# Expert layers' front: projection and statistics two quarters ahead, residual added by VectorE, four-step slots

## The diff under test

Projection and statistics of a quarter now run two quarters ahead of its gates on every engine; the projection of the first two quarters comes first. The matmul against the identity and ScalarE's copy are gone; VectorE adds the residual as it reads the projection from PSUM. The slot arithmetic has four dependent steps in place of six and one tensor fewer of each kind; the token number is written once by GpSimd. ScalarE's table is loaded in the attention stage and no longer in `moe`. The rows of experts 0 and 1 are loaded by a load each.

```diff
@@ attend, scalar
+            act.preload_act_table_set("natural_log_exp_and_others")
@@ moe
+        def loads_before(e):
+            return e if e < 2 else e // 2 + 1
@@ sync
-            for e in range(0, E_, 2):
+            for e in (0, 1, *range(2, E_, 2)):
+                more = 1 if e < 2 else 2
                 if e:
-                    sp.wait_ge(d_loaded, e // 2 * 16)
+                    sp.wait_ge(d_loaded, 16 * loads_before(e))
...
@@ gpsimd
+            nc.gpsimd.tensor_copy(rows[:, :, D], c.token[:]).then_inc(made, 1)
@@ vector
-            def statistics(chunks):
-                for ch in chunks:
+            def statistics(q):
+                for ch in chunks_of(q):
+                    tiles = slice(ch * TC, (ch + 1) * TC)
+                    dve.wait_ge(a_out_in_psum, ch + 1)
+                    nc.vector.tensor_tensor(x[:, tiles, :], psY[ch % 2][:].rearrange("p (i d) -> p i d", d=D),
+                                            c.X[:, tiles, :], ALU.add).then_inc(x_ready, 1)
                     dve.wait_ge(x_ready, ch + 1)
                     for j in range(ch * TC, (ch + 1) * TC):
                         nc.vector.bn_stats(st[:, j:j + 1, :], x[:, j:j + 1, :]).then_inc(stats, 1)
...
-                nc.vector.tensor_scalar(valid, loc1, float(CAP), None, ALU.is_le)
-                steps.then(nc.vector.tensor_scalar(first_slot, rank[:, tiles], -float(CAP),
-                                                   float(first_row + E_ * CAP - 1), ALU.mult, ALU.add))
-                steps.then(nc.vector.tensor_tensor(slot, first_slot, loc1, ALU.add))
-                steps.then(nc.vector.tensor_tensor(slot, slot, c.trash[:, tiles], ALU.subtract))
-                steps.then(nc.vector.tensor_tensor(slot, slot, valid, ALU.mult))
-                steps.then(nc.vector.tensor_tensor(dest, slot, c.trash[:, tiles], ALU.add))
+                steps.then(nc.vector.scalar_tensor_tensor(out=slot, in0=rank[:, tiles], scalar=-float(CAP), in1=loc1,
+                                                          op0=ALU.mult, op1=ALU.add))
+                steps.then(nc.vector.scalar_tensor_tensor(out=slot, in0=slot, scalar=float(first_row + E_ * CAP - 1),
+                                                          in1=c.trash[:, tiles], op0=ALU.add, op1=ALU.subtract))
+                steps.then(nc.vector.scalar_tensor_tensor(out=dest, in0=loc1, scalar=float(CAP), in1=slot,
+                                                          op0=ALU.is_le, op1=ALU.mult))
+                steps.then(nc.vector.tensor_tensor(dest, dest, c.trash[:, tiles], ALU.add))
                 nc.vector.tensor_copy(slot_i[:, tiles], dest).then_inc(slots_ready, 1)
-                nc.vector.tensor_copy(rows[:, tiles, D], c.token[:, tiles])
...
-            statistics(chunks_of(0))
+            statistics(0)
             deviations(0)
             normalise(0)
-            choose(0)
-            statistics(chunks_of(1)[:1])
-            assign(0)
-            statistics(chunks_of(1)[1:])
+            statistics(1)
             deviations(1)
-            normalise(1)
-            for q in range(1, QUARTERS):
+            for q in range(QUARTERS):
                 choose(q)
                 if q + 1 < QUARTERS:
-                    statistics(chunks_of(q + 1))
-                    deviations(q + 1)
                     normalise(q + 1)
                 assign(q)
+                if q + 2 < QUARTERS:
+                    statistics(q + 2)
+                    deviations(q + 2)
@@ scalar
-            act.preload_act_table_set("natural_log_exp_and_others")
...
+            for q in range(2):
+                for ch in chunks_of(q):
+                    copy_source(ch)
             invert_deviations(0)
             for q in range(QUARTERS):
...
                 for ch in chunks_of(q):
                     copy_tokens(ch)
                 if q + 1 < QUARTERS:
-                    copy_x(chunks_of(q + 1)[0])
+                    invert_deviations(q + 1)
+                if q + 2 < QUARTERS:
+                    for ch in chunks_of(q + 2):
+                        copy_source(ch)
                 copy_totals(q)
...
@@ tensor
+            project(0)
+            project(1)
...
             for q in range(QUARTERS):
...
                 for ch in chunks_of(q):
                     turn_tokens(ch)
                 for ch in chunks_of(q):
                     gate(ch)
-                if q + 1 < QUARTERS:
-                    add_to_x(chunks_of(q + 1)[0])
+                if q + 2 < QUARTERS:
+                    project(q + 2)
                 count(q)
-                if q + 1 < QUARTERS:
-                    add_to_x(chunks_of(q + 1)[1])
```

More of the change, by code:

```diff
@@ L833, in moe @@
         place = sb("place", [P, J, E_])
-        small = sb("small", [P, 6, J])
+        small = sb("small", [P, 4, J])
         slot_i = sb("slot_i", [P, J], i32)
@@ L853, in moe @@
         wg_loaded, made, filled = sem("wg_loaded"), sem("made"), sem("filled")
-        a_in_psum, aT_copied, x_in_psum, x_ready = (sem(n) for n in ("a_in_psum", "aT_copied", "x_in_psum", "x_ready"))
+        a_in_psum, aT_copied, a_out_in_psum, x_ready = (
+            sem(n) for n in ("a_in_psum", "aT_copied", "a_out_in_psum", "x_ready"))
         stats, steps_done = sem("stats"), sem("steps")
@@ L893, in _ @@
             sp.wait_ge(scattered, 16 * J)
-            for e in range(0, E_, 2):
+            for e in (0, 1, *range(2, E_, 2)):
+                more = 1 if e < 2 else 2
                 if e:
-                    sp.wait_ge(d_loaded, e // 2 * 16)
-                sp.dma_start(d_sb[:, e * S2:(e + 2) * S2, :],
-                             dispatched[first_row + e * CAP:first_row + (e + 2) * CAP, :]
+                    sp.wait_ge(d_loaded, 16 * loads_before(e))
+                sp.dma_start(d_sb[:, e * S2:(e + more) * S2, :],
+                             dispatched[first_row + e * CAP:first_row + (e + more) * CAP, :]
                              .rearrange("(s p) w -> p s w", p=P)).then_inc(d_loaded, 16)
@@ L903, in _ @@
             nc.gpsimd.memset(onehot[:, 0, :], 0.0).then_inc(made, 1)
+            nc.gpsimd.tensor_copy(rows[:, :, D], c.token[:]).then_inc(made, 1)
             for step in polar_ident:
                 nc.gpsimd.tensor_scalar(polar_ident[step][:], c.ident[:], step[0], None, ALU.mult).then_inc(polar_made, 1)
+            pool.wait_ge(made, 2)
             for q in range(QUARTERS):
@@ L977, in assign @@
                 steps.then(nc.vector.tensor_tensor(place[:, tiles], place[:, tiles], mine, ALU.mult))
-                loc1, valid, first_slot, slot, dest, total = (small[:, k, tiles] for k in range(6))
+                loc1, slot, dest, total = (small[:, k, tiles] for k in range(4))
                 steps.then(nc.vector.tensor_reduce(loc1, place[:, tiles], axis=AX.X, op=ALU.add))
-                nc.vector.tensor_scalar(valid, loc1, float(CAP), None, ALU.is_le)
-                steps.then(nc.vector.tensor_scalar(first_slot, rank[:, tiles], -float(CAP),
-                                                   float(first_row + E_ * CAP - 1), ALU.mult, ALU.add))
-                steps.then(nc.vector.tensor_tensor(slot, first_slot, loc1, ALU.add))
-                steps.then(nc.vector.tensor_tensor(slot, slot, c.trash[:, tiles], ALU.subtract))
-                steps.then(nc.vector.tensor_tensor(slot, slot, valid, ALU.mult))
-                steps.then(nc.vector.tensor_tensor(dest, slot, c.trash[:, tiles], ALU.add))
+                steps.then(nc.vector.scalar_tensor_tensor(out=slot, in0=rank[:, tiles], scalar=-float(CAP), in1=loc1,
[5 more added lines that the diff above has]
+                steps.then(nc.vector.tensor_tensor(dest, dest, c.trash[:, tiles], ALU.add))
                 nc.vector.tensor_copy(slot_i[:, tiles], dest).then_inc(slots_ready, 1)
-                nc.vector.tensor_copy(rows[:, tiles, D], c.token[:, tiles])
                 dve.wait_ge(exp_done, q + 1)
@@ L1024, in _ @@
                 u = e % 2
-                dve.wait_ge(d_loaded, (e // 2 + 1) * 16)
+                dve.wait_ge(d_loaded, 16 * loads_before(e) + 16)
                 if e >= 2:
@@ L1048, in copy_source @@
                 if ch >= 2:
-                    act.wait_ge(x_in_psum, ch - 1)
+                    act.wait_ge(a_out_in_psum, ch - 1)
                 nc.scalar.activation(aT[ch % 2][:], psT[ch % 2], ACT.Copy).then_inc(aT_copied, 1)
[L1052 to L1055, removed]
             def copy_tokens(ch):
@@ L1075, in copy_totals @@
                 nc.scalar.activation(work[:, quarter(q)], expd[:, quarter(q)], ACT.Exp).then_inc(exp_done, 1)
[L1077 to L1080, removed]
+            for q in range(2):
+                for ch in chunks_of(q):
+                    copy_source(ch)
             invert_deviations(0)
             for q in range(QUARTERS):
-                if q + 1 < QUARTERS:
-                    for ch in chunks_of(q + 1):
-                        copy_source(ch)
```

(42 more changed lines are left out.)

## The program it belongs to

```python
def _L0_ffn_ref(x, Wg, w1, w2):          # 16 experts, 128 -> 512 -> 128
    xr = x.reshape(-1, d)
    C = (S + E - 1) // E                 # 256 slots of an expert
    gate = jax.nn.softmax(xr @ Wg, axis=-1)
    idx = jnp.argmax(gate, axis=1)
    gates_s = jnp.take_along_axis(gate, idx[:, None], axis=1)[:, 0]
    onehot = jax.nn.one_hot(idx, E, dtype=jnp.int32)
    loc = jnp.sum((jnp.cumsum(onehot, axis=0) - 1) * onehot, axis=1)
    valid = loc < C
    loc_pad = jnp.minimum(loc, C)
    dispatched = jnp.zeros((E, C + 1, d), dtype=x.dtype).at[idx, loc_pad].set(xr)[:, :C]
    h = jax.nn.relu(jnp.einsum('ecm,emf->ecf', dispatched, w1))
    expert_out = jnp.einsum('ecf,efm->ecm', h, w2)
    gathered = expert_out[idx, jnp.minimum(loc, C - 1)]
    return (gathered * (gates_s * valid.astype(x.dtype))[:, None]).reshape(x.shape)
...
x = x + attention(_layernorm(x)); x = x + _L0_ffn_ref(_layernorm(x), Wg, w1, w2)
x = x + scan(_layernorm(x));      x = x + _L0_ffn_ref(_layernorm(x), Wg, w1, w2)
```

## The kernel as it stood

| | |
|---|---|
| median of three runs | 1823.49 us (1823.19 to 1824.54) |
| the profiled execution / its span | 1823.79 / 1821.7 us |
| first instructions of the second `moe` | 1647.04 us |
| GpSimd's first scatter, first `moe` | starts 935.01 us |
| GpSimd's last scatter, first `moe` | starts 995.74 us |
| third quarter's first scatter, second `moe` | starts 1714.40 us, after 8.07 us idle |
| VectorE, last reciprocal of `assign` of quarters 0 / 1 / 2 / 3, second `moe` | starts 1671.53 / 1695.50 / 1713.39 / 1721.72 us |
| VectorE: statistics of a chunk; `deviations`; `normalise` of a quarter | 0.87; about 1.05; 2.14 us |
| VectorE: `choose` of a quarter; `assign` of quarter 0 (1668.47 to 1671.74) | 1.78; 3.27 us |
| TensorE: turning normalised tokens; gate of a quarter | 2.14; 3.46 us |
| ScalarE: `copy_x` of a chunk | 0.60 us |

### Its profile

The page is one execution under the profiler, slowest core; times in us unless marked ns, Lnnn a source line. Parts: engine busy times, 40 slices in busy tenths (PEclk is TensorE's granted clock), DMA queues, the critical chain, the costliest instruction groups (busy, mean ns, idle before and its releaser), DMA issues. The chain is left out here.

```text
span 1821.7 us, 42526 instructions
## 1 busy us (share of the span) xinstructions
PE 1575.4 (86%) x13858; PEld 1033.3 (57%) x13858; DVE 1376.2 (76%) x2621; ACT 968.4 (53%) x2349; POOL 606.0 (33%) x414
## 2 busy tenths in 40 slices
PE   4499998999999999999973975899999999996476
PEld 3233333333333333333373865899999999986466
DVE  6799998998998999899343324688888888884422
ACT  4168787887887878787720322244444444442111
POOL 4600000000000000000015330988888888852434
PEclk9689999999999999999975997999999999996689
DMA  3320111100010011110062303011111222216240
GB/s 108 105 68 27 31 32 33 32 20 30 31 32 27 24 31 32 33 32 23 9 196 93 101 24 98 18 53 46 46 46 46 46 46 46 46 23 185 82 121 26
DMA packets 89446, 97.81 MB, mean 54 GB/s; under 512 B 12525, under 2 KB 74090, under 8 KB 89265
## 3 DMA queue, kind: packets, MB, share of 16 engines
q1 hardware_dynamic: 84144, 83.27, 16.1%
q0 software_dynamic: 5120, 12.26, 1.9%
HBM read 40.91 MB, written 31.85 MB: 40 GB/s over the span
## 5 line engine op out<-in xcount | busy, mean ns | idle before, releaser
L599 DVE TENSOR_REDUCE chunk_max<-ps_max 128x1 f32<-128x512 f32 (+3 forms) x1280 | 695.2, 605 | 64.2 <-PE ps_max L694 54.3
L645 ACT ACTIVATE probs<-ps_s 128x512 f32<-128x512 f32 (+3 forms) x1280 | 607.0, 534 | 174.9 <-PE ps_s L686 147.3
L1495 POOL TENSOR_TENSOR lane_products<-L,q 128x1024 f32<-128x1024 f32 x176 | 411.7, 2375 | 120.0 <-POOLq L1301 48.4
L667 PE MATMUL ps_s<-Qs,Ks 50*128 50x512 bf16 (+3 forms) x1280 | 377.4, 354 | 31.8 <-issue 12.8
L677 PE MATMUL ps_max<-Ks,Qs 48*128 48x512 bf16 (+3 forms) x1280 | 386.4, 361 | 13.8 <-POOL Vp L535 10.2
L740 PE MATMUL ps_o<-probs,Vp 128*32 128x512 f32 (+3 forms) x2560 | 344.0, 563 | 3.3 <-ACT probs L645 0.4
L667 PEld LDWEIGHTS ps_s<-Qs,Ks 50*128 50x128 bf16 x1280 | 113.8, 93 | 384.8 <-DVE chunk_max L599 325.3
L563 POOL COPY Vp<-V 128x128 f32 (+1 forms) x32 | 9.5, 299 | 739.7 <-PE ps_o L740 739.7
L1548 DVE TENSOR_TENSOR weighted<-exp_scores,psV_s 128x2048 f32<-128x2048 f32 x88 | 197.0, 2280 | 0.0
L1641 PE MATMUL psZT<-ident,weighted 128*128 128x128 f32 x1408 | 165.7, 273 | 1.8 <-DVE weighted L1548 1.8
L1641 PEld LDWEIGHTS psZT<-ident,weighted 128*128 128x128 f32 x1408 | 156.4, 140 | 2.0 <-DVE weighted L1548 2.0
(11 more groups left out here) (217 smaller groups left out, 2250.5 us busy)
## 6 DMA issues: line engine op xcount, KB each, us to landing
m_w<-in_L_ffn_w_dram SPq DMA_DIRECT2D x24, 512.0 KB, 6.9
dispatched<-blank SPq DMA_DIRECT2D x32, 258.0 KB, 3.0
m_d<-dispatched SPq DMA_DIRECT2D x16, 516.0 KB
L<-q SPq DMA_DIRECT2D x16, 448.0 KB
Qs<-q_parts SPq DMA_DIRECT2D x192, 32.0 KB
Ks<-k_parts SPq DMA_DIRECT2D x192, 32.0 KB
L<-q SPq DMA_DIRECT2D x20, 192.0 KB
L<-q SPq DMA_DIRECT2D x28, 128.0 KB
```

What stands on the lines that cost most here:

```text
L599: nc.vector.tensor_reduce(out, scores[:, 0:w], axis=AX.X, op=ALU.max).then_inc(max_reduced, 1)
L645: nc.scalar.activation(dst, ps_s[(k + r) % R][:, q0:], ACT.Exp, scale=SCALE).then_inc(exp_done, 1)
L667: last = nc.tensor.matmul(ps_s[(k + r) % R][:, q0:], K[r][rows, kt * P:(kt + 1) * P], Q[r][rows, g * QW + q0:(g + 1) * QW], start=True, st ...
L1495: return nc.gpsimd.tensor_tensor(out[:, l].rearrange("p (j m) d -> p j m d", m=LA), c.L[ch][:, :, l * LW:(l + 1) * LW].unsqueeze(2).broadc ...
```

## Forecast, written ahead of the run

GpSimd's scatters, starved by VectorE's late slots, were taken to bound each expert layer's front; 2 x (20 us of front less 2.2 for split loads) = 35.6 us gained, so 1788 us, between 1780 and 1799.

## Timing with the edit

The edit saved 1.6% of the run time.

With the change the kernel takes 1794.49 us (median of four, 1791.20 to 1796.62) against 1823.80 us before (median of four, 1823.19 to 1824.54): the ratio is 0.9836, with a 95% interval of 0.9824 to 0.9848. The profiled execution took 1792.63 us, its span 1790.9 us, 30.8 us less than before.

The account below looks back on a forecast made before the run.

Parts of the forecast that it names:

- Less waiting of GpSimd: In both expert layers GpSimd waits for VectorE's late slots; the four waits between quarters, some 43 us, were to nearly vanish.
- GpSimd bounds the front, 1.27 us a scatter: Each expert layer's front ends at GpSimd's last scatter; 0.96 us each plus 0.30 to the next, 40.5 us for 32.
- GpSimd waits 1 to 2 us once before quarter 1 and hardly later: Waits left between quarters in each expert layer after the change, sized at 1.5 us a layer.
- VectorE's own work for a quarter: Additions, statistics, deviations, normalising, choosing and assigning: near 10.7 us, 12 with the counts' wait, against GpSimd's 10.1.
- The first scatter stays where it is: Start of each layer's scatters: cheaper projection wins 1 to 1.5 us, offset by added work before the first assignment.
- Loading the rows of experts 0 and 1 in two loads, one behind the other, costs 2.2 us a layer: After the last scatter: two serial loads of 258 KB at 3.0 us replace 3.8 us, delaying the first expert's matmuls.
- VectorE no longer waits for a quarter's whole chain: In the front, VectorE's slots were to be freed from waiting for each quarter's projection, statistics and gate.
- 2 x 20 us of front: Gain up to the last scatter in both layers: 43/2 us of waits less 1.5, about 20 us a layer.

## Afterwards

### Why the prediction was right, and where it was off

The main cause of the measured 29.3 us: in each expert layer GpSimd's 32 scatters end the front, and GpSimd now starves less between the quarters. Its waits there fell from 21.3 and 21.4 us to 5.3 and 5.2 us, in the two layers together 32.2 us. Both parts of the change do this, the order in which projection and statistics run ahead and the residual moved to VectorE: each alone gives about half. Less waiting of GpSimd was the prediction's mechanism, and the time, 1794.5 us, lies in its range of 1780 to 1799, though 6.5 us above the 1788 named as likeliest.

- **GpSimd bounds the front, 1.27 us a scatter: right.** First to last scatter fell from 60.8 to 44.8 us; 31 steps of 1.27 are 39.4, and 5.3 of waits is the rest.
- **"GpSimd waits 1 to 2 us once before quarter 1 and hardly later": the term that failed.** It was sized at 1.5 us a layer and measured 5.3 and 5.2. VectorE's own work for a quarter was sized rightly, 10.7 us forecast and 10.8 measured with the scatters held back, against 10.1 us in which GpSimd scatters a quarter. But VectorE has this work before the slots of quarter 2 as well as before those of quarter 1, so the forecast's own figures gave 0.6 us there, which it left out; 0.8 and 0.7 us came. Before quarter 1 it is 2.5 and 4.0 us: the counts of quarter 1 stand on TensorE behind the projection of quarter 3, and VectorE waited 2.21 and 3.46 us for them where about 1.3 was allowed. Putting the counts first cut GpSimd's wait there to 0.2 and 0.6 us. Before quarter 3 it is 2.0 and 0.5 us, where VectorE stood still 5.56 and 3.99 us for the gate. With all scatters held back until the last slots were ready, that wait of VectorE was 1.42 us. So late signals of TensorE (the semaphore updates that release the engines waiting for it) beside the scatters, which a sum of busy times does not hold, are part of what is left. They also set what other orders are worth: with the counts first the kernel took 1804.5 us, 9 to 10 slower, with a wait of GpSimd of 14 us a layer before quarter 2, and the late signals behind it were gone when the scatters were held back.
- **"The first scatter stays where it is": a small miss.** It came 2.35 and 1.61 us sooner after the layer's start. With the residual moved to VectorE alone, in the old order, it came 3.1 and 2.6 us sooner; so the cheaper residual is enough for this, and the changed kernel keeps all but about 1 us of it. This miss and the one before it go against each other: 3.8 us a layer more of waiting than forecast, 2.0 us less (on average) up to the first scatter. Without that luck the time would have come some 4 us later.
- **Loading the rows of experts 0 and 1 in two loads, one behind the other, costs 2.2 us a layer: the sign right, the size near.** From the load's issue to the layer's end the traces show 2.8 and 1.3 us more than before; with the loads paired again the stretch was back (86.5 us against 89.1 split and 86.3 before, in the first layer). The two serial loads took 2.6 us and 2.6 to 2.9 us, not 3.0 each. Only the later start of the first expert's matmuls, 1.0 us a layer, is the same in all traces; the kernel with the counts first has the split too, and its stretch in the first layer was 86.6 us. The kernel's time with paired loads, 1793.0 us, does not stand clear of the changed kernel's 1794.5.
- **"VectorE no longer waits for a quarter's whole chain", put down to the order: half.** With the new order but the old residual the kernel took 1808.4 us, with the new residual but the old order 1808.8; the kernel before ran at 1825.9 beside them. Each is worth about 17 us alone, and together 29 to 31. The kernel with the new order also has the split loads, the shorter slot arithmetic and ScalarE's table loaded earlier; by the traces the last two give some 3.5 us at most, an estimate, and no run changes them alone. The order takes the chain off VectorE's path, but with the longer projection, on TensorE and ScalarE, the waits of GpSimd were still 12.5 to 12.8 us a layer, and with the short one in the old order 15.5 to 17.8.

The sum by the traces: 2 x 20 us of front was forecast and 18.2 and 17.6 came; 2 x 2.2 of loads was forecast and 4.0 came; 1.0 us went elsewhere. The median shows 1.9 us less than the two profiled executions do (29.3 against 31.2): the changed kernel's four times spread over 5.4 us, the ones before over 1.4. That late signals differ from execution to execution fits (GpSimd's waits were 3 us longer in the trace with paired loads), but it was not shown.

### What to carry to other kernels

Where one engine issues a fixed number of equal pieces and its end gates the stage, compute that floor (here 31 x 1.27 us) and look at what each quarter waits for; both a shorter chain and an order that takes it off the feeding engine pay, and here about equally. Do not size the rest by busy times alone if scatters run beside it: an order that looks better on paper (the counts first) lost 9 to 10 us. Splitting a load into two that wait for each other did not pay here, where TensorE turned both experts' rows before it went on: its matmuls started 1.0 us later. A consumer that starts on the first alone was not tried.

### What the runs showed of the hardware

TensorE's signals reached the other engines late while GpSimd's indirect DMAs ran. With the counts first, matmuls recorded to end by 944.2 us were signalled at 948.64, 956.43 and 956.49 us, in order, the last ones bunched within 0.11 us; the second layer repeated it (1673.94 and 1682.48 us, for records that ended by 1670.9). With the scatters held back no signal was over 0.6 us late. In the kernel before, with scatters too, a late signal of TensorE held VectorE or ScalarE up by at most 1.5 us at a time. In such rows the profile names a false releaser ("DMA Qs<-max_rows_dram", "remote"), as no semaphore of that DMA is waited for. While scatters ran, the traces also lack the records of many signals, of VectorE and ScalarE too; with the scatters held back none is missing in the front. So the recording itself is disturbed there, and whether it has a part in the delays is open: every time on record comes with a span and a clock from a trace, so no run shows a kernel without recording.

The Trainium skill, in "Perfetto Trace Analysis", section "Tensor Engine Instruction (MATMUL, LD_WEIGHTS)", says that the end of a matmul's record is an estimate from its size, and that the semaphore is pushed only when PSUM has acknowledged all bytes. The traces agree that the record's end and the signal are two things; the gap here was 5 to 13 us. By that rule the matmuls themselves may have ended late, or only their acknowledgement or signal. These runs don't tell which, nor whether the scatters act by their descriptors, their traffic or GpSimd's own work; TensorE's weight loads were recorded on time until 944 us. The granted clock doesn't explain it: it was 0.98 to 0.99 of full speed, the 2.4 GHz level, from 941.5 to 948.6 us, where the first 5 us of the wait lie, and 0.50, the 1.2 GHz level, until 956.4; at that level eight transposes took 1.94 us elsewhere in the same front, not 7.8.

The Trainium skill, in "DMA: Bandwidth & Descriptors", section "Anatomy of one DMA — SWDGE (gpsimd) path", puts most of a fixed cost of about 2 us down to the wait until the last byte is confirmed in the target memory. The traces agree in size: the first load goes out 2.5 to 2.7 us after the start of the last scatter, whose record takes 0.96 us. The piece is the same in both kernels, whatever the order of the front.
